# Splitting only k into high and low halves before the second attention, with q stored whole and split head by head

## The chip, the cores and the metric

The kernel runs on one core of a Trainium2 chip. The metric is the time of one execution in microseconds, as the median of several runs. Profiles are taken of one execution by the hardware profiler. The engines are PE (matrix products; PEld its weight loads), DVE, ACT, POOL and SP (which only issues transfers here).

## What is computed

Two layers on `x` of 4 x 512 x 256: a cross-attention with 16 heads of 16, and a block with self-attention (16 heads of 64) and a mixture of experts. What matters here is the self-attention of the second layer:

```python
xn = _rmsnorm(x, gamma1)
q = _rope((xn @ q_w + q_b) ..., theta)      # per head: 512 positions x 64
k = _rope((xn @ k_w + k_b) ..., theta)
scores = einsum('bhqd,bhkd->bhqk', q, k) / sqrt(64), causal
ctx = einsum('bhqk,bhkd->bhqd', softmax(scores), v)
```

The products of q and k keep more digits than one pass with rounded operands would: both are split into a high part (the value rounded to the type `F32R`) and a low part (value minus high part), and three of the four partial products are summed.

## The kernel before

The program goes stage by stage: first projection, first attention, second projection (`project2`), second attention (`attention` with `two`), then output product, routing, experts and sum. Stages hand over through tensors in HBM.

**Second projection.** Four batches of 512 tokens; each batch has eight units, one for q and one for k for each group of four heads (even unit: q, odd: k). For a unit PE makes two banks (L1046); then it makes half of v (`value_half`, L1059 and L1062). DVE rotates: four products with the tables of cosine and sine (L1172). POOL adds or subtracts them in pairs (L1100) into `rot`. ACT copies `rot`, rounded, into `roth` (`rotated_high`, L993), DVE writes `rot - roth` back over `rot` (`rotated_low`, L1179, two instructions of 128x512 for a unit), and SP stores both parts (L924): four stores of 256 KB for a unit, into `qs2` or `ks2`. DVE does `rotated_low` of unit n-1 behind the products of unit n. Between the units DVE, ACT and POOL do side work for the next batch (`aside`, `parts`): its residual sum, two norms and the parts of its input. In this side work L1150 starts the second root, L1156 scales the tokens that PE then transposes, and L1162 makes the input's low part, without which PE can't start the next batch.

**Second attention.** Heads are taken in 64 steps, with a ring of eight slots. For a slot SP loads four pieces of 64x512 (L451): q's high part and low part into the two halves of `qa`, k's high part into `ka`, k's low part into `km`. DVE copies k's high part into the other half of `ka` (L782, cast of 64x512). ACT multiplies q's high part by ones into `qm` (L726, `split`); row 64 of `qm` later takes the row of maxima. So `qa` against `ka` gives high and low of q by high of k in one product, and `qm` against `km` gives high by low and the subtraction of the maximum.

In step r PE makes the 512-wide score of head r (L612, L613), the shifted scores of head r-2 (L620, L622), the products with v of older heads (L629; every fourth step also the sums, L691), the turned row of maxima of head r-1 (L698), and the other scores of head r. DVE reduces each score to its row maxima (L774, 512, then 256, 384 and 128 wide), and does `split` of head r+1 right behind the 512-wide one. ACT does in this order: `split` of head r+1, the first two exponentials of head r-2 (L734), the copy of the row of maxima of head r-1 into `qm` (L746), the third exponential. PE's shifted score of head r-1 in the next step waits for that row copy. The 512-wide and the 256-wide score share a bank, so PE's next 512-wide score waits for DVE's 256-wide reduction. POOL masks the probabilities (L578) and adds them up (L591, L596), three additions for a head. The waits are written by hand, with semaphores counted per head (`ge`).

Of the kernel before, what the change touches and what calls it, by code (L numbers as in the profile page):

```python
# [16 lines left out]
P = 128  # L17
# [7 lines left out]
D2 = 64  # L25
# [329 lines left out]
def attention(nc, c, t, two):  # L355
# [17 lines left out]
    PEELED = 2  # L373
    NLOAD = 4 if two else 3
    NV = 1 if two else SB
# [5 lines left out]
    with a.stack:  # L381
# [58 lines left out]
        def _(sp):  # L440
            def load_stacks(it, j):

                for r in range(4 * j, 4 * j + 4):
                    if two:

                        ge(sp, st_done, it, 24, 3 * (r - SLOTS) + 3)
                        head = slice(32 * (r % 4), 32 * (r % 4) + 32)
                        quad_q, quad_k = stacks_q[2 * it + r // 4], stacks_k[2 * it + r // 4]
                        for dst, src in ((qa[0:D2, r % SLOTS, :], quad_q[0]), (qa[D2:P, r % SLOTS, :], quad_q[1]),
                                         (ka[0:D2, r % SLOTS, :], quad_k[0]), (km[0:D2, r % SLOTS, :], quad_k[1])):  # L450
                            sp.dma_start(dst.bitcast(F32), interleaved(src[:, head, :])).then_inc(loaded[r], 16)  # L451
                    else:
                        ge(sp, st_done, it, 24, 3 * (r - 8) + 3)
                        head = slice(D1 * r, D1 * r + D1)
                        sp.dma_start(qm[0:SP1, r, :].bitcast(F32), interleaved(stacks_q[it][:, head, :])).then_inc(loaded[r], 16)
                        sp.dma_start(km[0:SP1, r, :].bitcast(F32), interleaved(stacks_k[it][:, head, :])).then_inc(loaded[r], 16)
                        sp.dma_start(qm[KR:KR + 1, r, :].bitcast(F32), zero[:, :]).then_inc(loaded[r], 16)
# [52 lines left out]
            def inputs_stored(batches):  # L510

                if two:
                    for i in range(4):
                        sp.wait_ge(c.u_out[i], 64 * 2 * batches)
                    for i in range(2):
                        sp.wait_ge(c.v2_out[i], 16 * 2 * batches)
                    return
                for i in range(4):
                    sp.wait_ge(c.stack_out[i], 16 * 3 * batches)
                for n in range(2 * batches):  # L520
                    if n >= 2 * batches - 4:
                        sp.wait_ge(c.v1_out[n % 4], 32 * (n // 4 + 1))
# [84 lines left out]
        def _(pe):  # L607
# [26 lines left out]
            def step(it, r):  # L634
# [4 lines left out]
                if new:  # L639
                    if two:  # L640
                        pe.wait_ge(loaded[r], 16 * NLOAD * (it + 1))
                        ge(pe, split_dve, it, 8, r + 1)
                        ge(pe, split_act, it, 8, r + 1)
# [77 lines left out]
        def _(act):  # L721
            def split(it, r):

                sl = r % SLOTS
                act.wait_ge(loaded[r % 8], 16 * NLOAD * (it + r // 8 + 1))
                act.activation(qm[0:KR + 1, sl, :], qa[0:KR + 1, sl, :].bitcast(F32), ACT.Identity, scale=keep_q[0:KR + 1, 0:1])\  # L726
                   .then_inc(split_act, 1)
# [42 lines left out]
        def _(dve):  # L770
# [7 lines left out]
            def split(it, r):  # L778

                sl = r % SLOTS  # L780
                dve.wait_ge(loaded[r % 8], 16 * NLOAD * (it + r // 8 + 1))
                dve.tensor_copy(ka[D2:P, sl, :], ka[0:D2, sl, :].bitcast(F32)).then_inc(split_dve, 1)  # L782

# [58 lines left out]
def project2(nc, c, t):  # L842
# [3 lines left out]
    with a.stack:  # L846
# [41 lines left out]
        def flat(x):  # L888
            return x.rearrange("p i d -> p (i d)")

        @block.sync
        def _(sp):
# [25 lines left out]
            def store_unit(u):  # L918
                b, g, is_k = u // UNITS, u % UNITS // 2, u % 2
                dst = t["ks2" if is_k else "qs2"][SB * b + g]  # L920
                for part, (done, src) in enumerate(((rot_high, roth), (rot_low, rot))):
                    for half in range(2):
                        sp.wait_ge(done, 2 * u + half + 1)
                        sp.dma_start(dst[part, half], src[:, u % ROT, half, :].bitcast(F32))\  # L924
                          .then_inc(u_out[u % ROT], 16)
# [23 lines left out]
        def _(act):  # L949
# [38 lines left out]
            def rotated_high(u):  # L988
                if u >= ROT:
                    act.wait_ge(u_out[u % ROT], 64 * (u // ROT))  # L990
                for half in range(2):
# [9 lines left out]
            for b in range(B):  # L1001
                for n in range(UNITS):
                    if n == UNITS - 1 and b + 1 < B:
                        parts(b + 1)
                    if b + n:
                        rotated_high(UNITS * b + n - 1)
# [72 lines left out]
        def _(pool):  # L1079
# [15 lines left out]
            def unit(u):  # L1095
                if u >= ROT:
                    pool.wait_ge(u_out[u % ROT], 64 * (u // ROT))
                for half, op in ((0, ALU.subtract), (1, ALU.add)):
# [22 lines left out]
        def _(dve):  # L1121
# [54 lines left out]
            def rotated_low(u):  # L1176
                for half in range(2):
                    dve.wait_ge(rot_high, 2 * u + half + 1)
                    dve.tensor_sub(rot[:, u % ROT, half, :].bitcast(F32R), rot[:, u % ROT, half, :],  # L1179
# [15 lines left out]
            for b in range(B):  # L1195
                for n in range(UNITS):
# [4 lines left out]
                    unit(UNITS * b + n)  # L1201
                    if b + n:
                        rotated_low(UNITS * b + n - 1)
# [691 lines left out]
def program(nc, t, out):  # L1895
# [7 lines left out]
    scratch("o1", (QUADS, 4, 32, S))  # L1903
    scratch("qs2", (QUADS, 2, 2, P, S))
    scratch("ks2", (QUADS, 2, 2, P, S))
# [81 lines left out]
```

## Time and profile before

| what | us |
|---|---|
| median of 3 runs | 1315.44 |
| lowest and highest | 1308.97, 1318.56 |
| the profiled execution | 1313.69 |
| its span in the profile | 1311.9 |
| PE busy in the span | 1043.9 |
| DVE busy | 740.9 |
| ACT busy | 558.8 |
| POOL busy | 628.3 |

The span lies 1.8 us below the time of the same execution; the rest lies around it. Busy shares over the whole span mix stages with different limits, so they are read stage by stage below. A row of a timeline gives the start, the duration, the engine, the line of the kernel, the operation and its operands; an idle time before it stands at the end in brackets with what ended it.

### The profile page before, as it was taken

How to read it: one execution, taken by the hardware profiler on the slowest of the kernel's cores; microseconds unless marked ns; L12 is line 12 of the kernel's file. 1: busy time of each engine (PE TensorE's matmuls, PEld its weight loads, DVE VectorE, ACT ScalarE, POOL GpSimd, SP SyncE). 2: the span in 40 equal slices, each digit the busy share in tenths (PEclk: the TensorE clock that was granted, in tenths of full speed). 3: DMA queues.
4: the chain of work that ended last, by engine and by line, in shares of the span. 5: the costliest groups of instructions: out<-in, count | busy, mean ns of one | idle time of the engine just before them, and what ended most of it. 6: DMA issues, size and time to landing. Idle time of an engine off the chain costs nothing. (4 is left out here: it accounts for less than half of the span.)

```text
span 1311.9 us, 23463 instructions
## 1 busy us (share of the span) xinstructions
PE 1043.9 (80%) x5894; PEld 739.3 (56%) x5895; DVE 740.9 (56%) x2002; ACT 558.8 (43%) x1143; POOL 628.3 (48%) x965
## 2 busy tenths in 40 slices
PE   4858888984588898669999999976897359999841
PEld 2535544552456565446666666645675249999710
DVE  7645545556689989875555655520343573333344
ACT  1227666664232424356666666640322104555400
POOL 3002323335446454546666666645442146666376
PEclk9888899887799898979999999996998759999955
DMA  5675534343457566776766666538995104455644
GB/s 169 221 233 137 131 93 93 95 89 115 143 188 272 196 222 237 271 204 181 223 191 197 207 183 185 162 118 210 263 274 167 57 12 123 130 135 128 106 131 118
DMA packets 197884, 216.83 MB, mean 165 GB/s; under 512 B 67138, under 2 KB 131425, under 8 KB 197826
## 3 DMA queue, kind: packets, MB, share of 16 engines
q1 hardware_dynamic: 177618, 184.37, 46.4%
q0 software_dynamic: 6048, 16.52, 6.1%
q10 hardware_dynamic: 14160, 15.26, 3.9%
q8 instruction: 25, 0.41, 0.1%
q14 instruction: 33, 0.27, 0.1%
HBM read 127.76 MB, written 88.18 MB: 165 GB/s over the span
## 5 line engine op out<-in xcount | busy, mean ns | idle before, releaser
L774 DVE CUSTOM_DVE_ANT_0 a_junk<-a_sc,keep_mask_qk 128x512 bf16<-128x512 f32 (+3 forms) x512 | 231.6, 488 | 215.5 <-PE a_sc L613 204.0
L734 ACT ACTIVATE a_probs<-a_st 128x512 f32<-128x512 f32 (+1 forms) x384 | 196.0, 525 | 115.1 <-PE a_st L622 111.9
L578 POOL TENSOR_SCALAR_AFFINE_SELECT a_probs<-a_probs 128x128 f32<-128x128 f32 (+1 forms) x384 | 124.2, 330 | 241.5 <-ACT a_probs L734 241.3
L629 PE MATMUL a_ob<-a_probs,a_vals 128*32 128x512 f32 (+7 forms) x1024 | 151.7, 487 | 4.0 <-POOL a_probs L578 2.4
L1100 POOL TENSOR_TENSOR rope_rot<-rope_wqkv 128x512 f32<-128x512 f32 x64 | 93.6, 1479 | 107.8 <-DVE rope_wqkv L1172 107.7
L1728 POOL DMA_INDIRECT ex_xg<-an,ex_idc x78 | 79.4, 1018 | 59.0 <-issue 36.3
L612 PE MATMUL a_sc<-a_ka,a_qa 128*128 128x512 f32 (+3 forms) x256 | 86.4, 349 | 22.2 <-DVE a_ka L782 20.1
L622 PE MATMUL a_st<-rope_qm,rope_km 128*128 128x512 f32 (+3 forms) x256 | 75.7, 369 | 28.9 <-DMA a_vals<-vs 25.4
L1408 PE MATMUL mx_op<-keep_ow,mx_oT 128*128 128x256 f32 x256 | 70.8, 438 | 32.1 <-POOL mx_oT L1428 30.6
L1800 DVE COPY ex_w<-keep_w 128x514 f32 x78 | 34.2, 438 | 94.9 <-ACT ex_hid L1784 88.0
L622 PE MATMUL a_st<-a_qm,a_km 128*128 128x512 f32 (+3 forms) x256 | 84.9, 333 | 0.0
L596 POOL TENSOR_TENSOR a_part<-a_part,a_probs 128x256 f32<-128x256 f32 (+1 forms) x128 | 79.7, 623 | 10.1
L1760 PE MATMUL ex_hb<-ex_xT,ex_w 128*128 128x128 f32 x624 | 83.6, 277 | 0.0
L620 PE MATMUL a_st<-a_qa,a_ka 128*128 128x512 f32 (+3 forms) x256 | 82.0, 321 | 0.4 <-ACT a_qm L746 0.4
L1408 PEld LDWEIGHTS mx_op<-keep_ow,mx_oT 128*128 128x128 f32 x256 | 55.0, 220 | 45.3 <-POOL mx_oT L1428 23.8
L1769 PE MATMUL ex_yb<-keep_w,ex_hid 128*128 x312 | 80.3, 380 | 0.0
L1179 DVE TENSOR_TENSOR rope_rot<-rope_rot,rope_roth 128x512 fp32r<-128x512 f32 x64 | 75.4, 1218 | 6.7 <-ACT rope_roth L993 6.7
L1760 PEld LDWEIGHTS ex_hb<-ex_xT,ex_w 128*128 128x128 f32 x624 | 77.2, 194 | 0.1
L613 PE MATMUL a_sc<-a_km,a_qm 128*128 128x512 f32 (+3 forms) x256 | 76.6, 325 | 0.0
L1784 ACT ACTIVATE ex_hid<-ex_hb,ex_w 128x128 f32<-128x128 f32 x156 | 48.7, 363 | 65.1 <-issue 44.2
L622 PEld LDWEIGHTS a_st<-rope_qm,rope_km 128*128 128x128 f32 x256 | 46.6, 202 | 51.8 <-DMA a_vals<-vs 19.4
L622 PEld LDWEIGHTS a_st<-a_qm,a_km 128*128 128x128 f32 x256 | 48.2, 188 | 47.6 <-issue 42.3
(256 smaller groups left out, 2230.2 us busy)
## 6 DMA issues: line engine op xcount, KB each, us to landing
a_qa<-qs SPq DMA_DIRECT2D x128, 128.0 KB
ks<-rope_rot SPq DMA_DIRECT2D x56, 256.0 KB, 2.6
qs<-rope_rot SPq DMA_DIRECT2D x56, 256.0 KB, 2.4
o<-a_osb SPq DMA_DIRECT2D x48, 256.0 KB, 2.7
ye<-ex_y SPq DMA_DIRECT2D x78, 128.0 KB
qs<-rope_roth SPq DMA_DIRECT2D x32, 256.0 KB, 2.5
vs<-rope_vout SPq DMA_DIRECT2D x16, 512.0 KB, 3.3
ks<-rope_roth SPq DMA_DIRECT2D x32, 256.0 KB, 3.7
```

What stands on the lines that cost most here:

```text
L578: return pool.affine_select(out=cols, in_=cols, compare_op=ALU.is_ge, fill=0.0, base=0, pattern=[[0, cols.shape[1]], [1, P]], channel_mult ...
L596: pool.tensor_tensor(rest, rest, probs[:, h % 8, KCOL[kb]:KCOL[kb] + KLEN[kb]], ALU.add)\
L612: pe.matmul(out, qa[:, sl, q], ka[:, sl, k], start=True, stop=False)
L620: pe.matmul(out, ka[:, sl, k], qa[:, sl, q], start=True, stop=False)
L622: return pe.matmul(out, km[:, sl, k], qm[:, sl, q], start=not two, stop=True)
L629: mm = pe.matmul(ob[M * hh:M * hh + M, P * kb:S], vals[:, n % 2, kb, hq, :], probs[:, (4 * n + hq) % 8, KCOL[kb]:KCOL[kb] + KLEN[kb]], sta ...
L734: act.activation(probs[:, h % 8, lo:hi], st[:, lo:hi], ACT.Exp).then_inc(exp_done, 1)
L774: return dve.tensor_tensor_reduce(out=junk[:, JUNK[qb]:JUNK[qb] + n], in0=src, in1=c.mask_qk[:, S - n:S], scale=1.0, scalar=-3e38, op0=ALU ...
L1100: pool.tensor_tensor(rot[:, u % ROT, half, :], prod[:, u % 2, 2 * half, :], prod[:, u % 2, 2 * half + 1, :], op)\
L1408: mm = pe.matmul(op[i // 2][:, D * (i % 2):D * (i % 2) + D], oT[:, g % RING, P * i:P * i + P], ow[:, m, :], start=(m == 0 and i % 2 == 0), ...
L1760: mm = pe.matmul(hb[n % 2][:, P * m:P * m + P], w1[:, n % 2, FF * k + P * m:FF * k + P * m + P], xT[:, n % 2, k, :], start=(k == 0), stop= ...
L1769: mm = pe.matmul(yb[n % 2][:, 0:D], hid[:, n % 2, m, :], c.w2[:, bass.ds(e, 1), m, :], start=(m == 0), stop=(m == MC - 1))
```

## The change

In the projection `rotated_high` and `rotated_low` are done for k units alone. A q unit's `rot` is stored whole, two stores for four, as soon as POOL has written it. In the attention SP loads q whole, in one piece, into `qm` (three loads for four). DVE's `split` then makes q's high part in one half of `qa` (a cast), q's low part in the other (a subtraction that waits for the cast), and k's copy as before. ACT's product reads `qm` and writes it in place, and waits for the subtraction. PE waits for three instructions of DVE for a head.

```diff
-    NLOAD = 4 if two else 3
+    NLOAD = 3
...
-                        for dst, src in ((qa[0:D2, r % SLOTS, :], quad_q[0]), (qa[D2:P, r % SLOTS, :], quad_q[1]),
-                                         (ka[0:D2, r % SLOTS, :], quad_k[0]), (km[0:D2, r % SLOTS, :], quad_k[1])):
+                        for dst, src in ((qm[0:D2, r % SLOTS, :], quad_q), (ka[0:D2, r % SLOTS, :], quad_k[0]), (km[0:D2, r % SLOTS, :], quad_k[1])):
...
-                        ge(pe, split_dve, it, 8, r + 1)
+                        ge(pe, split_dve, it, 24, 3 * r + 3)
...
                 act.wait_ge(loaded[r % 8], 16 * NLOAD * (it + r // 8 + 1))
-                act.activation(qm[0:KR + 1, sl, :], qa[0:KR + 1, sl, :].bitcast(F32), ACT.Identity, scale=keep_q[0:KR + 1, 0:1])\
+                ge(act, split_dve, it, 24, 3 * r + 2)
+                act.activation(qm[0:KR + 1, sl, :], qm[0:KR + 1, sl, :].bitcast(F32), ACT.Identity, scale=keep_q[0:KR + 1, 0:1])\
...
                 dve.wait_ge(loaded[r % 8], 16 * NLOAD * (it + r // 8 + 1))
+                q = qm[0:D2, sl, :].bitcast(F32)
+                dve.tensor_copy(qa[0:D2, sl, :], q).then_inc(split_dve, 1)
+                ge(dve, split_dve, it, 24, 3 * r + 1)
+                dve.tensor_sub(qa[D2:P, sl, :], q, qa[0:D2, sl, :].bitcast(F32)).then_inc(split_dve, 1)
                 dve.tensor_copy(ka[D2:P, sl, :], ka[0:D2, sl, :].bitcast(F32)).then_inc(split_dve, 1)
...
+                if not is_k:
+                    for half in range(2):
+                        sp.wait_ge(rotated, 2 * u + half + 1)
+                        sp.dma_start(t["qs2"][SB * b + g, half], rot[:, u % ROT, half, :]).then_inc(u_out[u % ROT], 16)
+                    return
...
-                    if b + n:
+                    if b + n and n % 2 == 0:
                         rotated_high(UNITS * b + n - 1)
...
-                    if b + n:
+                    if b + n and n % 2 == 0:
                         rotated_low(UNITS * b + n - 1)
```

The counts of the waits on these stores and on `rot_high` and `rot_low` follow.

Two places show what moves. DVE in the projection, in a batch with side work: the end of one k unit's turn, where the products are L1172 before and L1184 after, and the subtractions (L1179, L1191) are those of the q unit in front. Before:

```order
L1172 SCALAR_TENSOR_TENSOR rope_wqkv<-p_ub,rope_bqk,rope_cos 128x512
L1172 SCALAR_TENSOR_TENSOR rope_wqkv<-p_ub,rope_bqk,rope_sin 128x512 x2
L1172 SCALAR_TENSOR_TENSOR rope_wqkv<-p_ub,rope_bqk,rope_cos 128x512
L1179 TENSOR_TENSOR rope_rot<-rope_rot,rope_roth 128x512 x2
L1150 TENSOR_SCALAR p_r<-p_ssum 128x4
L830 RECIPROCAL p_r<-p_r 128x4
```

And with the change:

```order
L1184 SCALAR_TENSOR_TENSOR rope_wqkv<-p_ub,rope_bqk,rope_cos 128x512
L1184 SCALAR_TENSOR_TENSOR rope_wqkv<-p_ub,rope_bqk,rope_sin 128x512 x2
L1184 SCALAR_TENSOR_TENSOR rope_wqkv<-p_ub,rope_bqk,rope_cos 128x512
L1162 TENSOR_SCALAR p_r<-p_ssum 128x4
L834 RECIPROCAL p_r<-p_r 128x4
```

The two subtractions between the products and the root step are gone behind a k unit; behind a q unit those of the k unit in front stay.

DVE in a step of the attention, between the 512-wide reduction of `a_sc` and the 256-wide one. Before:

```order
L774 ISA a_junk,a_mxr<-a_sc,keep_mask_qk 128x512
L774 ISA a_mxr 128x1
L782 CAST a_ka<-a_ka 64x512
L421 REGISTER_ALU
L774 ISA a_junk,a_mxr<-a_sc,keep_mask_qk 128x256
```

And with the change:

```order
L774 ISA a_junk,a_mxr<-a_sc,keep_mask_qk 128x512
L774 ISA a_mxr 128x1
L783 CAST a_qa<-a_qm 64x512
L421 REGISTER_ALU
L785 TENSOR_TENSOR a_qa<-a_qm,a_qa 64x512
L786 CAST a_ka<-a_ka 64x512
L421 REGISTER_ALU
L774 ISA a_junk,a_mxr<-a_sc,keep_mask_qk 128x256
```

A cast and a subtraction stand now in front of k's cast and of the 256-wide reduction.

## Rows read from the trace of the kernel before

**Rows 1.** Busy time by stretch: stretch, length, each engine (instructions), PE clock, DMA share, GB/s.

```profile
346.00:570.00 224.00, 181.69 (x680) 128.59 (x680) 190.88 (x285) 74.89 (x147) 115.23 (x86) 0.90 0.63 226
...
592.40:855.40 263.00, 262.20 (x1771) 176.18 (x1771) 154.25 (x498) 169.56 (x318) 174.48 (x332) 1.00 0.66 190
```

**Rows 2.** Single lines of the kernel: ns minimum/median/maximum, first and last start, form.

```profile
L1179 DVE TENSOR_TENSOR rope_rot<-rope_rot,rope_roth x64: 678/838/1784, 356.1 to 552.6; 128x512 fp32r<-128x512 f32 x64
...
L1100 POOL TENSOR_TENSOR rope_rot<-rope_wqkv x64: 1258/1300/1747, 350.2 to 549.9; 128x512 f32<-128x512 f32 x64
...
L782 DVE CAST a_ka<-a_ka x64: 355/887/1203, 566.8 to 855.4; 64x512 fp32r<-64x512 f32 x64
...
L596 POOL TENSOR_TENSOR a_part<-a_part,a_probs x128: 452/595/801, 579.5 to 873.8; 128x256 f32<-128x256 f32 x64, 128x128 f32<-128x128 f32 x64
```

**Rows 3.** Timeline of the second projection, rows of DVE, ACT and PE.

```profile
422.27 0.75 DVE L1172 SCALAR_TENSOR_TENSOR rope_wqkv<-p_ub,rope_bqk,rope_cos 128x512 f32<-128x512 f32 x1
...
429.16 0.75 DVE L1172 SCALAR_TENSOR_TENSOR rope_wqkv<-p_ub,rope_bqk,rope_cos_q 128x512 f32<-128x512 f32 x1
...
439.45 0.18 ACT L971 ACTIVATION_READ_ACCUMULATOR p_sq<-p_xn 128x1 f32 x1
...
440.19 1.29 DVE L1179 TENSOR_TENSOR rope_rot<-rope_rot,rope_roth 128x512 fp32r<-128x512 f32 x2 [2.21 <-ACT rope_roth L993]
...
450.69 0.73 DVE L1172 SCALAR_TENSOR_TENSOR rope_wqkv<-p_ub,rope_bqk,rope_cos 128x512 f32<-128x512 f32 x1
...
453.32 2.44 DVE L1179 TENSOR_TENSOR rope_rot<-rope_rot,rope_roth 128x512 fp32r<-128x512 f32 x2
453.48 0.40 PE L1046 MATMUL p_ub<-p_xh,rope_km 128*128 128x512 f32 x1
...
455.69 0.74 DVE L1172 SCALAR_TENSOR_TENSOR rope_wqkv<-p_ub,rope_bqk,rope_cos_q 128x512 f32<-128x512 f32 x1
...
530.85 0.49 PE L1059 MATMUL p_vb<-p_bvp,p_ones 33*128 33x512 f32 x1
...
535.65 0.49 PE L1059 MATMUL p_vb<-p_bvp,p_ones 33*128 33x512 f32 x1
```

**Rows 4.** Timeline of one step of the second attention, all engines.

```profile
703.67 0.72 ACT L726 ACTIVATE a_qm<-a_qa,a_keep_q 65x512 fp32r<-65x512 f32 x1
...
704.29 0.59 ACT L734 ACTIVATE a_probs<-a_st 128x512 f32<-128x512 f32 x1
...
706.72 0.49 PE L612 MATMUL a_sc<-a_ka,a_qa 128*128 128x512 f32 x1
...
707.28 0.39 PE L620 MATMUL a_st<-a_qa,a_ka 128*128 128x512 f32 x1
...
707.59 0.69 DVE L774 CUSTOM_DVE_ANT_0 a_junk<-a_sc,keep_mask_qk 128x512 bf16<-128x512 f32 x1
...
707.92 1.00 POOL L591 TENSOR_TENSOR a_part<-a_probs 128x384 f32<-128x384 f32 x1
...
708.32 0.89 DVE L782 CAST a_ka<-a_ka 64x512 fp32r<-64x512 f32 x1
...
709.00 1.33 POOL L596 TENSOR_TENSOR a_part<-a_part,a_probs 128x256 f32<-128x256 f32 x2
...
710.31 0.59 ACT L746 ACTIVATE a_qm<-a_mrow 1x512 fp32r<-1x512 f32 x1 [0.32 <-PE a_mrow L698]
...
710.71 0.42 DVE L774 CUSTOM_DVE_ANT_0 a_junk<-a_sc,keep_mask_qk 128x256 bf16<-128x256 f32 x1 [1.50 <-PE a_sc L613]
...
711.20 0.48 PE L612 MATMUL a_sc<-a_ka,a_qa 128*128 128x512 f32 x1
```

**Rows 5.** Groups by line: count, busy us, mean ns, idle before (first row 592 to 855 us).

```profile
L774 DVE CUSTOM_DVE_ANT_0 a_junk<-a_sc,keep_mask_qk 128x256 bf16<-128x256 f32 x55 | 23.4, 425 | 98.0 <-PE a_sc L613 98.0
...
L1179 DVE TENSOR_TENSOR rope_rot<-rope_rot,rope_roth 128x512 fp32r<-128x512 f32 x64 | 75.4, 1218 | 6.7 <-ACT rope_roth L993 6.7
```

**Rows 6.** Timeline of DVE in the first heads of the second attention.

```profile
573.13 0.42 DVE L782 CAST a_ka<-a_ka 64x512 fp32r<-64x512 f32 x1
...
588.66 1.17 DVE L782 CAST a_ka<-a_ka 64x512 fp32r<-64x512 f32 x1
```

More of the change, by code:

```diff
@@ L513, in inputs_stored @@
                     for i in range(4):
-                        sp.wait_ge(c.u_out[i], 64 * 2 * batches)
+                        sp.wait_ge(c.u_out[i], (64 if i % 2 else 32) * 2 * batches)
                     for i in range(2):
@@ L889, in flat, with stores @@
             return x.rearrange("p i d -> p (i d)")
+        def stores(u):
+            return 64 if u % 2 else 32
         @block.sync
@@ L919, in store_unit @@
                 b, g, is_k = u // UNITS, u % UNITS // 2, u % 2
-                dst = t["ks2" if is_k else "qs2"][SB * b + g]
+                if not is_k:
[3 more added lines that the diff above has]
+                    return
                 for part, (done, src) in enumerate(((rot_high, roth), (rot_low, rot))):
                     for half in range(2):
-                        sp.wait_ge(done, 2 * u + half + 1)
-                        sp.dma_start(dst[part, half], src[:, u % ROT, half, :].bitcast(F32))\
+                        sp.wait_ge(done, 2 * (u // 2) + half + 1)
+                        sp.dma_start(t["ks2"][SB * b + g, part, half], src[:, u % ROT, half, :].bitcast(F32))\
                           .then_inc(u_out[u % ROT], 16)
@@ L989, in rotated_high @@
                 if u >= ROT:
-                    act.wait_ge(u_out[u % ROT], 64 * (u // ROT))
+                    act.wait_ge(u_out[u % ROT], stores(u) * (u // ROT))
                 for half in range(2):
@@ L1096, in unit @@
                 if u >= ROT:
-                    pool.wait_ge(u_out[u % ROT], 64 * (u // ROT))
+                    pool.wait_ge(u_out[u % ROT], stores(u) * (u // ROT))
                 for half, op in ((0, ALU.subtract), (1, ALU.add)):
@@ L1177, in rotated_low @@
                 for half in range(2):
-                    dve.wait_ge(rot_high, 2 * u + half + 1)
+                    dve.wait_ge(rot_high, 2 * (u // 2) + half + 1)
                     dve.tensor_sub(rot[:, u % ROT, half, :].bitcast(F32R), rot[:, u % ROT, half, :],
@@ L1903, in program @@
     scratch("o1", (QUADS, 4, 32, S))
-    scratch("qs2", (QUADS, 2, 2, P, S))
+    scratch("qs2", (QUADS, 2, P, S))
     scratch("ks2", (QUADS, 2, 2, P, S))
```

## The prediction

> **What bounds the kernel now.** I read the busy time by stretch first. Two stretches matter, the second projection (346 to 570 us) and the second attention (the 263 us that hold 55 of its 64 head steps) [rows 1]. In the projection DVE is busy 191 of 224 us, more than any other engine; in the attention PE is busy 262 of 263 us and DVE 154. So the change takes work from an engine that bounds one stage and gives work to the same engine in a stage where another bounds. Then I read the instructions line by line. The subtraction L1179, which makes the low half of a rotated tile, has a minimum of 678 ns and a maximum of 1784 [rows 2]. The difference is POOL: its additions L1100 in the same stretch range from 1258 to 1747. The cast L782 reads 355 / 887 / 1203 in the same way. DVE and POOL hold each other up when both work from SBUF.
>
> The timeline of the projection gives its two floors [rows 3]: with no side work between two units DVE starts one every 5.00 us (450.69 to 455.69: four products, then two subtractions in 2.44), PE every 4.80 (530.85 to 535.65). They are almost equal. With the next batch's side work between the units the spacing is wider (422.27 to 429.16).
>
> The timeline of one head of the attention shows who waits [rows 4]. PE starts the 512-wide score at 706.72 and again at 711.20: a step is 4.48 us, and PE has no gap. DVE reduces that score (707.59), casts k (708.32, 0.89 us beside POOL's additions), and then stands idle 1.50 us before the 256-wide reduction at 710.71. Over the 55 steps that idle time is 98.0 us, 1.78 a step [rows 5]. This hole is where the change puts its new work.
>
> **What the change does, part by part.**
>
> *Projection, removed.* Of 64 subtractions 32 go, of 64 ACT copies L993 32 go, and half of q's stores. DVE loses 37.7 us of the 75.4 in the row of L1179 [rows 5]. How much is on the path I work out by units. (a) The last batch has no side work: PE's 4.80 takes the place of 5.00, 0.2 by 7 units, -1.4. (b) In each of the other three batches three intervals shorten. After a k unit DVE no longer subtracts for the q unit before it: the interval 422.27 to 429.16 of 6.89 falls to PE's 4.80, -2.1. At 440.19 two subtractions of a q tile stand between DVE and the root step L1150, on the chain that ends in the transposes of the next batch; L1150 would start when ACT's squares are done, at about 439.6, instead of 441.41: -1.8. The interval 450.69 to 455.69 falls to about 3.2, because PE ends that unit at about 453.9: -1.8. That is -5.7 a batch, -17 for three. Together -18 (bounds -12, if PE binds more of these intervals, and -26, if the subtractions left become shorter as POOL is met less).
>
> The ACT copies and the 32 stores of 256 KB I cost at nothing: ACT is busy 75 of 224 us there [rows 1], and in the list of waits no engine waits for a store of q. Nor do the 64 loads that go shorten anything in the attention's steps: PE waits for none there. In the order of waits nothing else moves.
>
> *Attention, added.* Each head gets a cast of q (64x512, the form of L782) and a subtraction (64x512; L1179 has the same length in the free dimension). Alone they cost 0.42 + 0.68 = 1.1 us, against a hole of 1.78. Beside POOL's block of additions (707.92 to 710.33, in two rows) each can wait for the addition in progress, 0.46 to 1.0 us. There is also a new wait: ACT's product into qm (L726), first of ACT's step, waits for the subtraction. Behind it in ACT's queue stand the first exponential (today started right behind the product, as at 704.29), the second, the copy of the row of maxima (710.31) and the third. PE needs the row copy, for its next 512-wide shifted score.
>
> Count from the start of the 512-wide score (706.72). DVE's reduction ends at 1.6. Let the subtraction end at A. ACT then does the product (703.67 to the next start at 704.29, 0.62), two exponentials (0.59 each) and the row copy (0.59): the copy ends at A + 2.4. PE's shifted score one step later waits for it, and from there (707.28) to the score after it (711.20) PE has 3.92 of work. Two steps are therefore no shorter than A + 2.4 + 3.92. With A = 2.75 (no collision: 1.6 + 0.42 + 0.05 + 0.68) two steps want 9.07 and have 8.96: +0.05 a step. With one addition of POOL in the way, A = 3.5, they want 9.82: +0.43. With two, A = 4.1: +0.73.
>
> A second loop runs through DVE: the cast of k follows the subtraction, then the 256-wide reduction (0.51), which frees the bank for the next score. With A = 3.5 the cast of k ends at 3.9 (free) to 4.6 (behind POOL), the next score at 4.5 to 5.2. The mean step is 263 / 55 = 4.78 [rows 1], 0.3 above the plain one: every fourth has about 1.2 us more of PE work, the sums, and that covers this; so up to 0.5 a step on the mean. Between 0 (the hole suffices) and 0.75 (both collide every time) I take 0.4, one addition in the way, which is what the cast of k shows today (median 887 against 355 alone). 55 by 0.4 = +22 (bounds 0 and +41).
>
> *Ramp.* In the first heads DVE has no hole: from 573.13 to 588.66 five steps take 3.11 us each [rows 6], with POOL running back to back at their end. Cast and subtraction come on top, 1.15 by 7 steps = +8 (bounds +4, +12). *Start.* Before the first score DVE now also does a cast and a subtraction, and ACT's product (0.71) comes after them and no longer before: 0.42 + 0.68 + about 0.6 = +1.7 (bounds +1.1, +2.6).
>
> Sum: -18 + 1.7 + 8 + 22 = +13.7. The profiled execution took 1313.69, so 1327.4; it lies 1.75 below the median of 1315.44, so on the scale of the medians 1329.
>
> One rule bears on the 0.4. The Trainium skill, "SBUF — State Buffer", section "Who interferes with whom", says that a VectorE instruction with two SBUF inputs contends with a GpSimd instruction that reads SBUF, and that whoever issues first holds the pair for the whole instruction. The rows agree for subtractions (L1100 up to 1747); for casts they do not show POOL held up: L596 stays at or below 801, the length of its wider form. By the rule taken literally on both sides, DVE and POOL would alternate, which is the second rival.
>
> **Rivals.**
>
> 1. *The hole absorbs it: faster.* If the later exponentials push POOL's additions out of DVE's way, A stays near 2.75, and steady steps cost nothing. It decides at 1.78 us of added time a step. Then -18 + 1.7 + 4 + 0 = -12, and with subtractions left that meet POOL less often -4 more in the projection: -16, 1299. For it: 1.1 us of work against 1.78 of hole. Against: today's cast meets POOL in nearly every step.
> 2. *DVE and POOL alternate.* Cast, subtraction and cast of k each wait out an addition (1.0, 0.8, 0.46), the cast of k ends at about 4.9, and a plain step takes 5.5. With the fourth steps covered by their sums +0.75 by 55 = +41; ramp +12, start +2: -18 + 55 = +37, 1352. For it: L1179 up to 1784 in the projection. Against: POOL's additions come in a block, and later in the step than today.
> 3. *The projection gives nearly nothing.* PE's 4.80 binds nearly everywhere, and of the three intervals only the one before L1150 shortens (1.8 by 3, and 1.4): -7 in place of -18, so 1340. For it: the equal floors of 5.00 and 4.80. Against: the 6.89 us intervals, in which PE is not the later one.
>
> **How the numbers follow.** About 1% (13 us) is what a measurement of this kernel tells from no change. Forecast (one collision a step, 1314 to 1342) 0.50; rival 1 0.18, rival 2 0.20, rival 3 0.12. The forecast lies on the 1% line, about half on each side. Slower by over 1%: 0.25 + 0.18 + 0.10 = 0.53. Faster by over 1%: the better part of rival 1, 0.15. Within 1%: 0.32. The range reaches from just under rival 1 to just over rival 2: 1299 to 1353; the forecast's own is 1314 to 1342.
>
> **What would show it.** Right: 32 subtractions left in L1179 and the stretch of the projection shorter by about 18; in the attention the new subtraction at a mean near 1 us, head steps near 5.15 on the mean in place of 4.78, PE no longer busy throughout, and ACT's product waiting for DVE with the row copy late for PE. The projection term is wrong if the units stay at 6.8 after k units, the steady term if the idle time before the 256-wide reduction only shrinks and steps stay at 4.8. If the attention grows by less than 18 us, the forecast's sign is wrong.

## The result and the profile after

| | before | after |
|---|---|---|
| median, us | 1314.90 (4 runs) | 1332.33 (4 runs) |
| lowest to highest, us | 1308.97 to 1318.56 | 1326.73 to 1334.80 |
| profiled execution, us (its span) | 1313.69 (1311.9) | 1326.73 (1324.5) |

The ratio of after to before is 1.0141, with a 95% interval of 1.0090 to 1.0193: about 17 us slower. The profiled execution of after is the quickest of its four.

Line numbers shift: L1046 is now L1058, L1179 is L1191, L1100 is L1112, L612 and L613 are L611 and L612, L620 is L619; in the attention the cast of q is L783, the subtraction L785, the cast of k L786, POOL's additions L590 and L595.

Busy time by stretch, as in [rows 1]: the projection, and the 56 steps of the attention from the eighth 512-wide reduction to the last (before: from the one at 592.48 to the one at 859.13).

```profile
346.00:552.00 206.00, 174.60 (x680) 126.56 (x678) 158.83 (x260) 54.65 (x114) 108.33 (x86) 0.93 0.58 206
...
580.94:877.15 296.21, 278.12 (x1792) 176.69 (x1792) 241.02 (x617) 169.25 (x323) 197.66 (x337) 1.00 0.50 149
```

The columns are those of [rows 1]. PE has the same 1790-odd products as in before's 56 steps, but now stands idle 18 us of 296; DVE is busy 241 us where it was about 156; and POOL, to which the change gives nothing, 198 where it was 177. With the starts of DVE's products and 512-wide reductions as marks, the two spans divide so:

| stretch | before | after | difference | predicted |
|---|---|---|---|---|
| start to DVE's first product | 348.68 | 347.12 | -1.6 | 0 |
| projection, first to last product | 200.38 | 183.95 | -16.4 | -18 |
| last product to first 512-wide reduction | 19.72 | 18.00 | -1.7 | +1.7 |
| first 8 reductions (7 steps) | 23.70 | 31.87 | +8.2 | +8 |
| next 56 steps | 266.65 | 296.21 | +29.6 | +22 |
| last reduction to the end | 452.8 | 447.4 | -5.4 | 0 |

The first and the last row are scatter: the stages there have the same instructions, and in the nine experiments below the last stretch takes 448 to 458 us, without relation to the edit. Without these two rows the change costs 19.7 us in the traces, against 17.4 between the medians.

The lines that answer to [rows 2]: single lines of after, ns minimum/median/maximum.

```profile
L1191 DVE TENSOR_TENSOR rope_rot<-rope_rot,rope_roth x32: 693/1047/1778, 362.9 to 533.8; 128x512 fp32r<-128x512 f32 x32
...
L783 DVE CAST a_qa<-a_qm x64: 412/415/1020, 545.6 to 873.0; 64x512 fp32r<-64x512 f32 x64
...
L785 DVE TENSOR_TENSOR a_qa<-a_qm,a_qa x64: 684/798/1383, 546.1 to 874.1; 64x512 fp32r<-64x512 f32 x64
...
L786 DVE CAST a_ka<-a_ka x64: 412/682/1224, 546.7 to 875.1; 64x512 fp32r<-64x512 f32 x64
...
L590 POOL TENSOR_TENSOR a_part<-a_probs x64: 992/1006/1325, 564.0 to 890.8; 128x384 f32<-128x384 f32 x64
```

32 subtractions are left in the projection. In the attention each operation has its length alone as its minimum (0.41, 0.68, 0.41 us) and is 0.6 to 0.8 us longer at its maximum.

The projection's timeline after (DVE, and one row of PE), which answers to [rows 3]:

```profile
416.70 0.75 DVE L1184 SCALAR_TENSOR_TENSOR rope_wqkv<-p_ub,rope_bqk,rope_cos 128x512 f32<-128x512 f32 x1
...
421.21 0.75 DVE L1184 SCALAR_TENSOR_TENSOR rope_wqkv<-p_ub,rope_bqk,rope_cos_q 128x512 f32<-128x512 f32 x1
...
441.17 0.73 DVE L1184 SCALAR_TENSOR_TENSOR rope_wqkv<-p_ub,rope_bqk,rope_cos 128x512 f32<-128x512 f32 x1
...
445.62 0.75 DVE L1184 SCALAR_TENSOR_TENSOR rope_wqkv<-p_ub,rope_bqk,rope_cos_q 128x512 f32<-128x512 f32 x1 [1.73 <-PE p_ub L1058]
...
441.30 0.50 PE L1058 MATMUL p_ub<-p_xh,rope_qm 128*128 128x512 f32 x1 [3.08 <-DVE p_xlo L1174]
```

The interval that was 422.27 to 429.16 (6.89) is now 416.70 to 421.21 (4.51). The one that was 450.69 to 455.69 (5.00) is 441.17 to 445.62 (4.45): DVE waits there 1.73 us for PE.

Then two steps of the attention, all engines, which answer to [rows 4]:

```profile
703.51 1.00 POOL L590 TENSOR_TENSOR a_part<-a_probs 128x384 f32<-128x384 f32 x1
...
703.77 1.02 DVE L783 CAST a_qa<-a_qm 64x512 fp32r<-64x512 f32 x1
...
704.59 1.66 POOL L595 TENSOR_TENSOR a_part<-a_part,a_probs 128x256 f32<-128x256 f32 x2
...
704.83 1.10 DVE L785 TENSOR_TENSOR a_qa<-a_qm,a_qa 64x512 fp32r<-64x512 f32 x1
...
705.96 0.72 ACT L726 ACTIVATE a_qm<-a_qm,a_keep_q 65x512 fp32r<-65x512 f32 x1 [2.10 <-DVE a_qa L785]
...
706.59 1.06 ACT L734 ACTIVATE a_probs<-a_st 128x512 f32<-128x512 f32 x2
...
707.67 0.58 ACT L746 ACTIVATE a_qm<-a_mrow 1x512 fp32r<-1x512 f32 x1
...
708.31 0.50 PE L619 MATMUL a_st<-a_qa,a_ka 128*128 128x512 f32 x1 [0.53 <-ACT a_qm L746]
...
708.53 0.41 DVE L783 CAST a_qa<-a_qm 64x512 fp32r<-64x512 f32 x1
...
708.98 0.77 DVE L785 TENSOR_TENSOR a_qa<-a_qm,a_qa 64x512 fp32r<-64x512 f32 x1
...
709.30 1.32 POOL L590 TENSOR_TENSOR a_part<-a_probs 128x384 f32<-128x384 f32 x1
...
709.68 1.22 DVE L786 CAST a_ka<-a_ka 64x512 fp32r<-64x512 f32 x1
...
709.79 0.72 ACT L726 ACTIVATE a_qm<-a_qm,a_keep_q 65x512 fp32r<-65x512 f32 x1 [1.12 <-DVE a_qa L785]
```

In the first head POOL's additions are already running when DVE starts: the cast takes 1.02, the subtraction 1.10 and ends at 705.93. ACT has waited 2.10 us for it; the product, two exponentials and the row copy follow without a gap (705.96 to 708.25), and PE's shifted score starts when the row copy ends. As ACT was late, POOL's next additions are late too (709.30), and in the next head the cast and the subtraction are almost free (0.41, 0.77), but the cast of k takes 1.22. So the heads alternate, and with them the steps: the means of the four steps of a group were 4.50, 4.56, 5.49 and 4.50 us, and are 5.31, 4.75, 6.33 and 4.77.

The list of waits in the 56 steps (engine, its operation, whom it waited for: us in all, times, longest):

```profile
ACT a_qm L726 <- DVE a_qa L785: 97.9, 56, 2.6
...
DVE a_junk L774 <- PE a_sc L612: 41.2, 28, 2.0
...
PEld a_st L619 <- ACT a_qm L746: 21.2, 22, 1.0
...
PE a_st L619 <- ACT a_qm L746: 15.2, 28, 0.7
```

ACT waits for the subtraction in every head. PE waits for the row copy, which it never did before in these steps: there its shifted score started 0.86 us behind the end of the row copy (710.90 by [rows 4]); in after it starts 0.06 behind it in the head shown.

```profile
711.76 0.39 PE L620 MATMUL a_st<-a_qa,a_ka 128*128 128x512 f32 x1
```

The hole of [rows 5], DVE waiting 98.0 us for PE in 55 steps, has shrunk to 41.2, and is there in every second step only.

### The profile page after: what moved, and what is told of

Read it like the earlier page. It is cut to its first block and busy times, and to the rows that moved or that the text cites. A ratio compares the mean times of both kernels' runs of the same rounds, so it can differ in the third digit from the quotient of the medians.

```text
span 1324.5 us, 23412 instructions
## 1 busy us (share of the span) xinstructions
PE 1045.3 (79%) x5894; PEld 734.2 (55%) x5895; DVE 803.8 (61%) x2098; ACT 535.9 (40%) x1111; POOL 644.3 (49%) x965
## 5 line engine op out<-in xcount | busy, mean ns | idle before, releaser
L734 ACT ACTIVATE a_probs<-a_st 128x512 f32<-128x512 f32 (+1 forms) x384 | 188.4, 520 | 58.5 <-PE a_st L621 56.1
L628 PE MATMUL a_ob<-a_probs,a_vals 128*32 128x512 f32 (+7 forms) x1024 | 148.3, 472 | 3.2 <-POOL a_probs L577 2.4
L1112 POOL TENSOR_TENSOR rope_rot<-rope_wqkv 128x512 f32<-128x512 f32 x64 | 88.0, 1392 | 98.6 <-DVE rope_wqkv L1184 98.5
L611 PE MATMUL a_sc<-a_ka,a_qa 128*128 128x512 f32 (+3 forms) x256 | 88.3, 356 | 23.8 <-ACT a_qm L726 17.5
L619 PE MATMUL a_st<-a_qa,a_ka 128*128 128x512 f32 (+3 forms) x256 | 86.3, 337 | 18.5 <-ACT a_qm L746 18.5
L726 ACT ACTIVATE a_qm<-a_qm,a_keep_q 65x512 fp32r<-65x512 f32 x64 | 46.3, 723 | 128.1 <-DVE a_qa L785 128.1
L595 POOL TENSOR_TENSOR a_part<-a_part,a_probs 128x256 f32<-128x256 f32 (+1 forms) x128 | 89.6, 700 | 10.0
L1812 DVE COPY ex_w<-keep_w 128x514 f32 x78 | 38.9, 499 | 91.3 <-ACT ex_hid L1796 88.9
L1420 PE MATMUL mx_op<-keep_ow,mx_oT 128*128 128x256 f32 x256 | 65.0, 412 | 31.4 <-POOL mx_oT L1440 30.0
L612 PE MATMUL a_sc<-a_km,a_qm 128*128 128x512 f32 (+3 forms) x256 | 78.2, 331 | 0.0
L590 POOL TENSOR_TENSOR a_part<-a_probs 128x384 f32<-128x384 f32 x64 | 73.4, 1146 | 5.3
L1420 PEld LDWEIGHTS mx_op<-keep_ow,mx_oT 128*128 128x128 f32 x256 | 51.4, 205 | 43.1 <-POOL mx_oT L1440 23.5
```

The source lines that it names most:

```text
L595: pool.tensor_tensor(rest, rest, probs[:, h % 8, KCOL[kb]:KCOL[kb] + KLEN[kb]], ALU.add)\
L611: pe.matmul(out, qa[:, sl, q], ka[:, sl, k], start=True, stop=False)
L619: pe.matmul(out, ka[:, sl, k], qa[:, sl, q], start=True, stop=False)
L628: mm = pe.matmul(ob[M * hh:M * hh + M, P * kb:S], vals[:, n % 2, kb, hq, :], probs[:, (4 * n + hq) % 8, KCOL[kb]:KCOL[kb] + KLEN[kb]], sta ...
L734: act.activation(probs[:, h % 8, lo:hi], st[:, lo:hi], ACT.Exp).then_inc(exp_done, 1)
L1112: pool.tensor_tensor(rot[:, u % ROT, half, :], prod[:, u % 2, 2 * half, :], prod[:, u % 2, 2 * half + 1, :], op)\
```

## The experiments

A step below is a mean over the same 56 steps, by the starts of the 512-wide reduction: 4.76 us before, 5.29 after. "A" is, as in the prediction, the end of the subtraction counted from the start of the 512-wide score: in after 3.61 in one head and 2.71 in the next. Every ratio is to the kernel before, run on the same chip.

| kernel | ratio, 95% interval | step, us |
|---|---|---|
| after | 1.0141, 1.0090 to 1.0193 | 5.29 |
| projection alone | 0.9808, 0.9770 to 0.9845 | 4.75 |
| attention alone | 1.0282, 1.0246 to 1.0319 | 5.29 |
| ACT without a wait | 0.9980, 0.9955 to 1.0005 | 4.92 |
| short additions | 0.9910, 0.9875 to 0.9944 | 4.79 |
| k first | 1.0318, 1.0280 to 1.0357 | 5.61 |
| product behind the first exponential | 1.0073, 1.0048 to 1.0099 | 5.09 |
| product behind the second exponential | 1.0028, 1.0003 to 1.0053 | 4.99 |
| product behind the row copy | 1.0156, 1.0128 to 1.0184 | 5.33 |
| ACT rounds | 0.9882, 0.9850 to 0.9914 | 4.75 |

### The two halves of the change apart

After's projection with before's attention:

```diff
-                        for dst, src in ((qm[0:D2, r % SLOTS, :], quad_q), ...
+                        for dst, src in ((qa[0:D2, r % SLOTS, :], quad_q), (qa[D2:P, r % SLOTS, :], quad_q), ...
...
-                q = qm[0:D2, sl, :].bitcast(F32)
-                dve.tensor_copy(qa[0:D2, sl, :], q).then_inc(split_dve, 1)
-                ge(dve, split_dve, it, 24, 3 * r + 1)
-                dve.tensor_sub(qa[D2:P, sl, :], q, qa[0:D2, sl, :].bitcast(F32)).then_inc(split_dve, 1)
```

> The projection stage of the changed kernel with the attention stage of the kernel before (four loads a head, DVE casts k only; both halves of qa are loaded from the whole q, so q's low part is replaced by q itself and the products differ from the reference's). Theory: the two halves of the change add up. The projection keeps what the changed kernel's trace shows, 183.95 us from its first to its last product instead of 200.38, and about 1.7 us at the hand-over, and the attention goes back to 4.76 us a step: 1315 - 18 = 1297 us, 1292 to 1302. Rival: the shorter projection is itself a cause of the slower attention (its last stores or PE's half clock run on into it), so that part of the 38 us stays: above 1305 us. Second rival: the projection's 16 us were hidden elsewhere: 1308 to 1315 us.

Measured: 1286.69 us against 1308.79: 22 us faster by the medians, 25 by the ratio of 0.9808 (20 to 30 by its interval). That lies under the 1292 to 1302 expected, which was counted from a before of 1315. The projection took 182.39 us, the 56 steps 266.21 as in before. The stretch from the last product to the first reduction shrank to 16.38, so 3.3 us came there, where 1.7 was expected: that part is the projection's, not the attention's.

Before's projection with after's attention:

```diff
-                if not is_k:
-                    for half in range(2):
-                        sp.wait_ge(rotated, 2 * u + half + 1)
-                        sp.dma_start(t["qs2"][SB * b + g, half], rot[:, u % ROT, half, :]).then_inc(u_out[u % ROT], 16)
-                    return
+                dst = t["ks2" if is_k else "qs2"][SB * b + g]
...
-                        for dst, src in ((qm[0:D2, r % SLOTS, :], quad_q), ...
+                        for dst, src in ((qm[0:D2, r % SLOTS, :], quad_q[0]), ...
```

> The projection stage of the kernel before (both parts of q rounded, subtracted and stored) with the attention stage of the changed kernel, which loads q's high part as if it were the whole q, so q's low part comes out zero. Theory: the attention's loss stands by itself, 8.2 us in the first eight heads and 29.6 us in the 56 steps after them: 1315 + 36 = 1351 us, 1344 to 1357, with steps that alternate about 4.75 and 5.3 to 6.3 us. Rival: the attention's loss needs what the changed projection hands over; then under 1340 us.

Measured: 1348.98 us, as expected: 40 us slower by the medians, 37 by the ratio of 1.0282; 296.29 us for the 56 steps, with the same alternation as after (5.31, 4.75, 6.33, 4.77), and 33.65 for the seven before. From the last product to the first reduction it took 21.35, 1.6 more than before. The halves add up within the measurement: -1.9% and +2.8% are +0.9%, the lower end of the interval of after. The attention loses by itself; it needs nothing from the projection.

### Whose wait is it: ACT's or DVE's own queue

q is loaded twice; ACT's product needs DVE no longer, and DVE does the same three operations:

```diff
-                        for dst, src in ((qm[0:D2, r % SLOTS, :], quad_q), ...
+                        for dst, src in ((qm[0:D2, r % SLOTS, :], quad_q), (qa[0:D2, r % SLOTS, :], quad_q), ...
...
-                ge(act, split_dve, it, 24, 3 * r + 2)
                 act.activation(qm[0:KR + 1, sl, :], ...
...
+                ge(dve, split_act, it, 8, r + 1)
+                dve.tensor_sub(qa[D2:P, sl, :], q, qm[0:D2, sl, :].bitcast(F32)).then_inc(split_dve, 1)
+                dve.tensor_copy(qa[0:D2, sl, :], q).then_inc(split_dve, 1)
                 dve.tensor_copy(ka[D2:P, sl, :], ka[0:D2, sl, :].bitcast(F32)).then_inc(split_dve, 1)
```

> The changed kernel with q loaded twice, so that ACT makes the masked high part in place without waiting for DVE; DVE still does all three operations a head (the subtraction against ACT's product, then the cast of q in place, then the cast of k), in the same place of its queue. Theory A (the added time is ACT's wait for the subtraction, 103 us of idle time over 58 steps, which delays the exponentials and the row copy that PE waits for): the steps come back to 4.75 to 4.85 us and the time to 1303 to 1310 us. Theory B (the added time is DVE's queue: cast of k, then the 256-wide reduction, then the next score on PE): the steps stay at 5.15 to 5.3 us and the time at 1325 to 1335 us, whoever ACT waits for.

Measured: 1306.33 us, ratio 0.9980, the time as theory A had it; 4.92 us a step, a little above its 4.75 to 4.85. (The order of q's two operations on DVE had to turn with it.) Its waits in the 56 steps:

```profile
ACT a_probs L734 <- PE a_st L622: 76.5, 138, 1.0
...
ACT a_qm L746 <- PE a_mrow L698: 22.9, 28, 1.3
```

No line of PE waiting for the row copy is left; ACT waits for PE again, and no more the other way round. DVE was busy 231 of these 275 us, hardly less than the 241 of after: its load alone is not what made the step 5.29. Some 0.16 us a step stays. In the list of waits PE's next score waits for DVE's reductions (3.6 us in 14 steps, its weight load 9.0 in 24), of which the list of before has no line; no run isolates it.

### Without collisions

POOL's additions cut to 8 columns, everything else as in after:

```diff
-                        pool.tensor_tensor(acc, probs[:, h % 8, P:S], probs[:, h % 8, KCOL[1]:KCOL[1] + KLEN[1]], ALU.add)\
+                        pool.tensor_tensor(acc[:, 0:8], probs[:, h % 8, P:P + 8], probs[:, h % 8, KCOL[1]:KCOL[1] + 8], ALU.add)\
...
-                            rest = part[:, h % 8, P * (kb - 1):S - P]
-                            pool.tensor_tensor(rest, rest, probs[:, h % 8, KCOL[kb]:KCOL[kb] + KLEN[kb]], ALU.add)\
+                            rest = part[:, h % 8, P * (kb - 1):P * (kb - 1) + 8]
+                            pool.tensor_tensor(rest, rest, probs[:, h % 8, KCOL[kb]:KCOL[kb] + 8], ALU.add)\
```

> The changed kernel with POOL's additions of the attention cut to 8 columns (the sums of the softmax are incomplete, so the output is not the reference's); everything else, the waits too, stands. Theory (the subtractions and casts are long only where they lie beside POOL's additions, two operations in every second head): the subtraction falls to about 0.75 us and the q cast to about 0.4 us in all heads, the steps to 4.75 to 4.9 us, the time to 1303 to 1312 us. Rival (the length of the chain is the operations' own and ACT's wait is there in any case): steps of 5.15 us or more and 1325 us or more.

Measured: 1299.41 us, ratio 0.9910, 4.79 us a step: the steps as the theory had them, the time a little under its range. The subtraction and ACT's wait for it (here L789, L730):

```profile
L789 DVE TENSOR_TENSOR a_qa<-a_qm,a_qa x64: 684/685/903, 546.1 to 845.9; 64x512 fp32r<-64x512 f32 x64
...
ACT a_qm L730 <- DVE a_qa L789: 86.1, 56, 2.2
```

The median subtraction takes its time alone, A is 2.61 in the mean. This is the pair of lines to learn from: ACT still waits 86.1 us for DVE, in every head, and yet the step is only 0.03 longer than before. The wait as such costs nothing while A stays under 2.64 (8.96 less 6.32, by the prediction's rule); what cost 0.5 us a step in after was the 0.9 us by which A was later in every second head. POOL's own time also falls here (123 of 268 us busy), so this run alone would not part POOL's load from the collisions; with the run before it and the last one below (POOL 208 and 197 us busy in their 56 steps, 4.92 and 4.75 us a step) it does.

### The price of a later subtraction

k's cast goes first, so that A is later in every head:

```diff
+                dve.tensor_copy(ka[D2:P, sl, :], ka[0:D2, sl, :].bitcast(F32)).then_inc(split_dve, 1)
                 dve.tensor_copy(qa[0:D2, sl, :], q).then_inc(split_dve, 1)
                 ...
                 dve.tensor_sub(qa[D2:P, sl, :], q, qa[0:D2, sl, :].bitcast(F32)).then_inc(split_dve, 1)
-                dve.tensor_copy(ka[D2:P, sl, :], ka[0:D2, sl, :].bitcast(F32)).then_inc(split_dve, 1)
```

> The changed kernel with DVE's three operations of a head in another order: cast of k first, then cast of q, then subtraction, after which ACT may make its product. DVE's work and the place of its end are the same; only ACT is released later, by the cast of k (0.909 us in the mean of the changed kernel). Theory A (ACT's wait is what makes the step longer): some 0.4 to 0.9 us more a step, 25 to 50 us over 56, 1345 to 1380 us. Theory B (DVE's queue): no difference from the changed kernel, 1325 to 1337 us.

Measured: 1354.13 us, ratio 1.0318, the time as theory A had it; 5.61 us a step, 0.32 more than after, a little under the 0.4 expected. A is 4.05 to 4.32 in the four steps of a group.

### Where the product may stand in ACT's queue

The wait stays, but the product of the next head is moved down ACT's step. Behind the first exponential:

```diff
-                if two and there(it, r + 1):
-                    split(it, r + 1)
                 if there(it, r - 2):
                     ge(act, pv_done, it, 8, 4 * ((r - 10) // 4) + 4)
                     exps(0)
+                if two and there(it, r + 1):
+                    split(it, r + 1)
```

> The changed kernel with ACT's product of the next head moved behind the first 512-wide exponential only. Theory A: the first exponential (0.59 us) now lies in the wait that stands ahead of the product (2.1 us in one head and 1.1 us in the next), the second exponential and the row copy are still late by the rest, so about half of what the move behind the row copy gives: 1310 to 1322 us. Theory B: nothing changes, 1325 to 1337 us.

Measured: 1320.72 us, ratio 1.0073, 5.09 us a step: inside the range of theory A, at its upper end. The measure that it named, half of what the move behind the row copy gives, does not hold, since that move gave nothing (below).

Behind the second exponential (the same two lines behind `exps(1)`):

> The changed kernel with ACT's product of the next head behind the second 512-wide exponential and ahead of the row copy. In the changed kernel the subtraction ends 3.61 us after the start of the 512-wide score in every second head; only the product and the row copy (1.2 us) then stand between it and PE's shifted score, so that two steps want 3.6 + 1.2 + 3.92 = 8.7 us, less than the 8.96 of the kernel before. Theory (ACT's queue behind the late subtraction is the added time): steps of 4.8 to 4.95 us, 1300 to 1313 us. Rival (DVE's own queue, by the late cast of k, holds the steps wherever the product stands, as the 1320 us with the product behind the first exponential may mean): 5.05 us or more, 1317 us or more.

Measured: 1315.38 us, ratio 1.0028, 4.99 us a step: between the two expectations. DVE's timeline shows why:

```profile
687.29 0.69 DVE L774 CUSTOM_DVE_ANT_0 a_junk<-a_sc,keep_mask_qk 128x512 bf16<-128x512 f32 x1 [0.23 <-issue]
...
687.90 1.08 DVE L783 CAST a_qa<-a_qm 64x512 fp32r<-64x512 f32 x1
689.02 1.10 DVE L785 TENSOR_TENSOR a_qa<-a_qm,a_qa 64x512 fp32r<-64x512 f32 x1
690.04 0.68 DVE L786 CAST a_ka<-a_ka 64x512 fp32r<-64x512 f32 x1
690.75 0.42 DVE L774 CUSTOM_DVE_ANT_0 a_junk<-a_sc,keep_mask_qk 128x256 bf16<-128x256 f32 x1
...
692.10 0.69 DVE L774 CUSTOM_DVE_ANT_0 a_junk<-a_sc,keep_mask_qk 128x512 bf16<-128x512 f32 x1 [0.23 <-issue]
```

The row copy is in time again for PE in every head, so POOL's additions start at the same place in every step, and now the cast and the subtraction meet them in every head (1.08 and 1.10; A is 3.67 in the mean). ACT's chain is no longer too long, but DVE's is: from one 512-wide reduction to the next, 4.81 us, it has no gap but 0.23, and PE's next score waits for the 256-wide reduction. That is the prediction's second loop.

Behind the row copy:

```diff
                     act.activation(qm[KR:KR + 1, h % SLOTS, :], mrow[0:1, :], ACT.Copy).then_inc(row_set, 1)
+                if two and there(it, r + 1):
+                    split(it, r + 1)
```

> The changed kernel with ACT's product of the next head moved behind the row copy of the step, so that a late subtraction on DVE holds up neither the two 512-wide exponentials nor the row copy; loads, DVE's work and its order stand as changed. Theory A: the steps fall to 4.75 to 4.95 us and the time to 1298 to 1310 us. Theory B (DVE's queue, or PE's first score that needs the product, is next in line and as long): steps of 5.15 us or more, 1322 us or more.

Measured: 1331.97 us, ratio 1.0156, 5.33 us a step: nothing gained, as theory B had it. Rows of its timeline, ACT and PE:

```profile
704.75 0.58 ACT L744 ACTIVATE a_qm<-a_mrow 1x512 fp32r<-1x512 f32 x1 [1.31 <-PE a_mrow L697]
...
705.36 0.72 ACT L726 ACTIVATE a_qm<-a_qm,a_keep_q 65x512 fp32r<-65x512 f32 x1
...
706.21 0.49 PE L611 MATMUL a_sc<-a_ka,a_qa 128*128 128x512 f32 x1 [0.40 <-ACT a_qm L726]
```

ACT no longer waits for the subtraction. The row copy waits for PE, the product comes behind it, and PE's first score of the next head waits for the product (56 times in 56 steps). The three plain steps of a group are all alike, 5.07 to 5.08. The wait was moved to another loop, through PE.

### A form that asks less of DVE

```diff
-                        for dst, src in ((qm[0:D2, r % SLOTS, :], quad_q), ...
+                        for dst, src in ((qm[0:D2, r % SLOTS, :], quad_q), (qa[0:D2, r % SLOTS, :], quad_q), ...
...
+            def high(it, r):
+                sl = r % SLOTS
+                ge(act, split_dve, it, 16, 2 * r + 1)
+                act.activation(qa[0:D2, sl, :], qa[0:D2, sl, :].bitcast(F32), ACT.Identity).then_inc(rounded, 1)
...
                 if there(it, r - 2):
                     exps(1)
+                if two and there(it, r + 1):
+                    high(it, r + 1)
...
-                dve.tensor_copy(qa[0:D2, sl, :], q).then_inc(split_dve, 1)
-                ge(dve, split_dve, it, 24, 3 * r + 1)
-                dve.tensor_sub(qa[D2:P, sl, :], q, qa[0:D2, sl, :].bitcast(F32)).then_inc(split_dve, 1)
+                ge(dve, split_act, it, 8, r + 1)
+                dve.tensor_sub(qa[D2:P, sl, :], q, qm[0:D2, sl, :].bitcast(F32)).then_inc(split_dve, 1)
```

> A form that asks less of DVE: q is loaded twice, ACT makes the masked high part in place at the start of the step without waiting for DVE, DVE subtracts it from the second copy (no cast of q on DVE), and ACT rounds that copy in place between the second exponential and the row copy. Theory A (no wait of ACT for a late DVE; 0.41 to 0.80 us less on DVE a head): steps of 4.75 to 4.85 us, the first eight heads in about 28.5 us, 1293 to 1304 us. Rival (the rounding of about 0.6 us on ACT stands ahead of the row copy, for which PE's shifted scores wait): steps of 5.1 us or more, 1315 us or more.

Measured: 1296.03 us, ratio 0.9882 (0.9850 to 0.9914): faster than before and after. Its 56 steps, in the columns of [rows 1]:

```profile
578.93:844.94 266.01, 265.71 (x1794) 178.71 (x1793) 211.62 (x560) 200.88 (x378) 197.40 (x337) 1.00 0.70 191
```

PE is busy throughout again (265.71 of 266.01), at 4.75 us a step, while ACT does 29 us more than before and DVE 55 more. The first seven steps took 27.92 us, 4.2 more than before. What the projection gains is kept, and the attention pays only at its start.

## Why the prediction was right

The forecast was 1329 and the median is 1332.33; the change is slower by 1.4%, on the side of the 1% line that had the largest chance. Term by term:

- **Projection, -18: right in sum, with one interval off.** -16.4 in the profile of after; the nine traces with the changed projection lie between 182.4 and 185.1 us. After a k unit 6.89 became 4.51 (-2.4, predicted -2.1); the interval before L1150 went from 9.25 to 7.67 (-1.6, predicted -1.8); the last batch gave -1.5 (predicted -1.4). The interval 450.69 to 455.69 was to fall by 1.8 to 3.2 and fell by 0.55 to 4.45 (the same interval of the two other batches by 0.24 and 0.81): the step "because PE ends that unit at about 453.9" took PE's product spacing as it was. Now PE stands idle 3.08 us just ahead of this unit (441.30), and a few products later the granted clock is down, as the stretches of after show (the clock is the third number from the end):

```profile
440.90:442.60 1.70, 1.30 (x6) 1.08 (x7) 1.70 (x4) 0.00 (x0) 0.00 (x0) 1.00 0.87 321
442.80:446.10 3.30, 3.30 (x8) 1.96 (x6) 1.57 (x3) 1.26 (x2) 2.44 (x2) 0.50 1.02 344
```

  At 0.50, the lower of its two levels (1.2 GHz), a product starts every 0.43 us for 0.23; six of the unit's products do, which is 1.2 us of the 1.25 that the interval is longer than forecast. The other traces bear this out. With short additions, whose projection is the same, the clock stayed up in this interval, and it took the 3.2 us of the forecast:

```profile
442.36:445.59 3.23, 3.10 (x13) 2.29 (x13) 2.71 (x6) 0.30 (x1) 1.69 (x2) 1.00 1.01 356
```

  The nine traces with the changed projection hold 27 such intervals, three in each. In four of them the clock stayed at 1.00, and they took 3.22 to 3.24 us; in the 23 others it was down for a part or all of the interval, and they took 4.39 to 5.66. That the sum still comes to -16.4 is in part luck: 1.7 of it is one interval of the profile of before (460.70 to 471.01, 10.31 us, with the clock at 0.50 in it), which took 8.65 us in the run of the attention alone, with the same projection. The third rival, that the projection gives nearly nothing, is out by the run with the projection alone.
- **Start, +1.7: right for the attention, and a term was missing.** The attention alone adds 1.6 us between the last product and the first score. But the projection takes 3.3 off the same stretch. The first load of the attention was issued 9.2 us behind the last product in before (558.23) and 5.8 us behind it in after (536.90). On SP, after:

```profile
532.64 1.52 SPq L936 DMA_DIRECT2D ks<-rope_roth  x2
534.21 0.97 SPq L936 DMA_DIRECT2D ks<-rope_rot  x2
536.90 0.60 SPq L450 DMA_DIRECT2D a_qm<-qs  x1
```

  In before two more stores of q's low part, which wait for DVE's last subtractions, stand in front of these. The prediction had costed the stores of q at nothing because no engine waits for one inside the stage; at the stage's end SP's loads stand behind them.
- **Ramp, +8: right.** +8.2. With short additions these steps still take 31.71 us, so it is DVE's own added work, not the collisions.
- **Steady, +22: right mechanism, the size off.** The rule "two steps are therefore no shorter than A + 2.4 + 3.92" holds: with the A of 3.61 of every second head it asks 9.93 us, and two plain steps took 10.06. With k first it asks 10.53 for the pair of plain steps with the largest A, 4.21, and 10.66 was measured. With short additions it asks 8.93, under the 8.96 of before, and the loss is gone. (Pairs go from one start of PE's 512-wide score to the second one after it.) Two things around it were wrong. "One addition in the way" in each head isn't what happens: one head meets two, the next meets none for q, because ACT's lateness moves POOL's additions with it; the late head alone sets the pair. And the sums were to cover 0.3 of the step: they cover nothing, every fourth step went from 5.49 to 6.33. Half of 9.93 - 8.96 over 56 steps is 27; the rest to 29.6 is 0.09 us a pair, of the order of the 0.13 by which a plain pair exceeds the rule.
- **The second loop** (cast of k, 256-wide reduction, next score) is there, but shorter than ACT's in after. It shows as soon as ACT is relieved: 4.84 us in the plain steps with the product behind the second exponential.
- **Rivals 1 and 2.** The hole absorbs 1.1 us of work, as rival 1 said, where nothing meets POOL (4.79 with short additions), and nearly as much where no queue waits for it too early (4.75 with "ACT rounds", DVE 1.0 us a step more busy than before). DVE and POOL do hold each other up, but the collisions fall in the same heads, so the step is 5.29 and not the 5.5 of rival 2. One reading of the prediction was wrong: the 801 ns of L596 are not the length of its wider form. In the trace of before that form takes 0.73 us in the four heads where no cast is running as it starts, and 0.79 in the 60 others, so casts do hold POOL up, if by little.

## What to carry to other kernels

A hole in an engine's timeline says how much work fits, not by when its result must be there. Before you fill it, follow the result: here a 1.1 us piece fitted into 1.78 us of idle time, and still cost 0.5 us a step, since it stood ahead of another engine's whole queue and ended up to 0.9 us late in every second head. The cures are to let the other engine start from the data itself, or to move the waiting instruction down its queue as far as the next consumer allows; moved too far, as behind the row copy, it holds up that consumer.

## What the runs showed of the hardware

- DVE's casts and POOL's additions hold each other up too, not only subtractions and additions. The cast of q takes 0.41 us, and 1.02 where an addition has been running since 0.26 us before; it ends 0.28 us after that addition does. The other way round a cast costs little: in the traces of after and k first an addition that starts while a cast is running is 0.06 us longer than alone (0.73 to 0.79 for 128x256), and one that starts while a subtraction is running 0.33 us (0.46 to 0.79, 0.73 to 1.06 and 0.99 to 1.32 for 128, 256 and 384 columns). The Trainium skill, "SBUF — State Buffer", section "Who interferes with whom", says that whoever issues first holds the shared ports for the whole instruction, casts in a fast mode among them. The rows agree that the later one waits; in which mode these casts run, no run shows. What changes from head to head in after is which of the two started first: POOL's first addition starts 0.33 us behind the start of the 512-wide reduction in one head and 1.38 in the next.
- Work taken from DVE can put a stretch of lower clock in the way of PE. Ahead of the unit named above PE stood idle for 3.06 to 3.10 us in all 27 places, and the granted clock was down in the unit in 23 of them and up in four. In before the idle time was 3.55 us in the same batch, and the clock, which had fallen within it, was up again at 449.98, just ahead of the unit. So the same idle time was met by both outcomes; these rows price the lower clock (3.2 us became 4.4 to 5.7) and don't tell when it comes.
